# Three groups' tokens transposed through DRAM scratch and VectorE, and a new order of SyncE's queue

### Which function is being tuned?

```python
# layer 0: one of three branches, by sequence
out_nr  = gelu(x @ w1_nr + b1_nr) @ w2_nr + b2_nr
out_tsr = gelu(x @ w1_tsr + b1_tsr) @ w2_tsr + b2_tsr
h = gelu(gelu(x @ w1_sr + b1_sr) @ w2_sr + b2_sr); out_sr = h @ w3_sr + b3_sr
y = x + select(branch, out_nr, out_tsr, out_sr)
x = layernorm(y) * gamma + beta
# layer 1: one of eight experts, by sequence (128 -> 512 -> 128)
h = gelu(x @ Wi[e] + bi[e])
r = h @ Wo[e] + bo[e] + x
out = layernorm(r) * gamma1[e] + beta1[e]
```

### What was edited?

For groups 4, 5 and 6 the normalised tokens are no longer transposed by TensorE. SyncE writes `n_tok` to a DRAM scratch (`bounce_out`), reads it back with four transfers that exchange 32 by 32 blocks (`bounce_in`), VectorE transposes within the blocks into `nT` (`turn_n`, between finishing a pair and normalising the next group), and ScalarE's copy with gamma and beta reads `nT` instead of PSUM, ahead of `gelu_fin` of the next loop turn. A normalisation into a buffer of `n_tok` waits for the write to scratch instead of the transposes. SyncE's loop is written out in a new order; the experts' input weights 12 and 13 stand ahead of the first-layer weights of group 6, and 14 and 15 behind that group's blocks.

```diff
+    BOUNCED = (4, 5, 6)
...
+        n_dram = nc.dram_tensor("n_dram", [len(BOUNCED) * G, S, H], F32).ap()
+        n_blocks = sb("n_blocks", [P, len(BOUNCED), G, S])
+        nT = sb("nT", [P, G, S])
...
+            def bounce_out(n):
+                sp.wait_ge(n_ready, n * G + G)
+                sp.dma_start(n_dram[(n - 4) * G:(n - 3) * G].rearrange("n s h -> s n h"), n_tok[:, n % 2]).then_inc(n_bounced[n], 16)
+
+            def bounce_in(n):
+                sp.wait_ge(n_bounced[n], 16)
+                for b in range(P // B):
+                    cols = slice(b * B, b * B + B)
+                    sp.dma_start(n_blocks[cols, n - 4].rearrange("t n (m h) -> t (n m) h", h=B),
+                                 n_dram[(n - 4) * G:(n - 3) * G, :, cols].rearrange("n (m t) h -> t (n m) h", t=B)
+                                 ).then_inc(n_blocks_loaded[n], 16)
...
-            for g in range(NG):
-                if g + 6 < NG:
-                    load_w_first(g + 6)
-                if g > 0 and g + 2 < NG:
-                    load_w_hid((g + 2) * G, G)
-                if g + 6 < NG:
-                    load_x_blocks(g + 6)
-                if 1 <= g < NG - 1:
-                    store((g - 1) * G, G)
+            load_w_hid(3 * G, 2)
+            load_w_first(6)
+            load_x_blocks(6)
+            load_w_hid(3 * G + 2, 2)
+            bounce_out(4)
+            load_w_first(7)
+            bounce_in(4)
+            load_w_hid(4 * G, G)
+            load_x_blocks(7)
+            bounce_out(5)
+            load_w_hid(5 * G, G)
+            bounce_in(5)
+            store(0, G)
+            bounce_out(6)
+            load_w_hid(6 * G, G)
+            bounce_in(6)
+            store(G, G)
+            store(2 * G, G)
+            load_w_hid(7 * G, G)
+            for g in range(3, NG - 2):
+                store(g * G, G)
...
-                    pe.wait_ge(x1T_copied, 2 * n - 2)
-                    transpose_n(n - 1)
+                    if n - 1 not in BOUNCED:
+                        pe.wait_ge(x1T_copied, 2 * n - 2)
+                        transpose_n(n - 1)
...
             def copy_x1T(n):
-                act.wait_ge(x1T_done, 2 * n + 2)
-                nc.scalar.activation(group(x1T, n), p_t[:], ACT.Identity, bias=cols0[:, BETA:BETA + 1],
+                if n in BOUNCED:
+                    act.wait_ge(nT_turned, n - 4 + 1)
+                else:
+                    act.wait_ge(x1T_done, 2 * n + 2 if n < 4 else 10)
+                nc.scalar.activation(group(x1T, n), nT[:] if n in BOUNCED else p_t[:], ACT.Identity, bias=cols0[:, BETA:BETA + 1],
...
                     gelu_hidden(i + 2, ex[2])
+                    if n - 2 in BOUNCED:
+                        copy_x1T(n - 2)
                     gelu_fin(n)
                     gelu_hidden(i + 3, ex[3])
-                    copy_x1T(n - 1)
+                    if n - 1 not in BOUNCED:
+                        copy_x1T(n - 1)
                 else:
                     gelu_hidden(i + 1, ex[1])
                     gelu_hidden(i + 2, ex[2])
+                    if n - 2 in BOUNCED:
+                        copy_x1T(n - 2)
...
+            def turn_n(n):
+                if n - 1 in BOUNCED:
+                    dve.wait_ge(x1T_copied, 2 * n)
+                dve.wait_ge(n_blocks_loaded[n], 16 * (P // B))
+                nc.vector.transpose(flat(nT), flat(n_blocks[:, n - 4])).then_inc(nT_turned, 1)
...
             def norm0(n):
                 par = n % 2
                 if n >= 2:
-                    dve.wait_ge(x1T_done, 2 * n - 2)
+                    if n - 2 in BOUNCED:
+                        dve.wait_ge(n_bounced[n - 2], 16)
+                    else:
+                        dve.wait_ge(x1T_done, 2 * n - 2)
                     dve.wait_ge(residual_ready, n - 1)
...
                 finish_pair(2 * g, ex)
+                if n - 1 in BOUNCED:
+                    turn_n(n - 1)
                 if n < NG:
                     norm0(n)
```

More of the change, by code:

```diff
@@ L115, in conditional_then_expert_layers @@
         xT_turned = sem("xT_turned")
+        n_bounced = {n: sem(f"n_bounced{n}") for n in BOUNCED}
+        n_blocks_loaded = {n: sem(f"n_blocks_loaded{n}") for n in BOUNCED}
+        nT_turned = sem("nT_turned")
         w_in_loaded = sem("w_in_loaded")
```

### What did one profiled run look like?

The page is one execution under the profiler, slowest core; times in us unless marked ns, Lnnn a source line. Parts: engine busy times, 40 slices in busy tenths (PEclk is TensorE's granted clock), DMA queues, the critical chain, the costliest instruction groups (busy, mean ns, idle before and its releaser), DMA issues.

```text
span 100.2 us, 3179 instructions
## 1 busy us (share of the span) xinstructions
PE 92.7 (93%) x762; PEld 88.2 (88%) x762; DVE 70.8 (71%) x281; ACT 64.9 (65%) x192; POOL 60.3 (60%) x109
## 2 busy tenths in 40 slices
PE   5999999999999999999779999999999999999910
PEld 5896767999989999999679999999999999999900
DVE  2156295976561999797828948698769985978870
ACT  0736577784777989577942887588846657857600
POOL 4009946359999199659940896459607948504260
PEclk9999999999999999999999999999999999999997
DMA  2999999989999993874699899816474432030312
GB/s 54 279 290 341 171 346 380 303 299 369 407 378 338 373 238 91 230 124 114 185 268 197 189 326 352 238 49 173 142 196 128 129 120 73 0 105 7 105 52 56
DMA packets 24645, 20.56 MB, mean 205 GB/s; under 512 B 7986, under 2 KB 19506, under 8 KB 24498
## 3 DMA queue, kind: packets, MB, share of 16 engines
q1 hardware_dynamic: 24192, 20.08, 67.4%
q10 hardware_dynamic: 434, 0.27, 1.1%
HBM read 18.24 MB, written 2.10 MB: 203 GB/s over the span
## 4 chain that ended last, share of the span: by engine, by line
SPq 40%; PE 38%; issue 9%; DVE 5%; DMA 3%; POOLq 1%; POOL 1%; DVEq 0%
PE p_out L497 15%; PE p_hid L474 15%; SPq L215 10%; SPq L223 7%; SPq L201 6%; SPq L206 5%; SPq L179 4%; DMA w_hid<-in_wi_dram 3%; PE p_last L447 3%; SPq L228 2%; PE p_lo L410 2%; PE p_t L463 1%; DVE tok L803 1%; SPq L180 1%; SPq L235 1%
## 5 line engine op out<-in xcount | busy, mean ns | idle before, releaser
L647 ACT ACTIVATE hidT<-p_hid,b_hid 128x128 f32<-128x128 f32 x128 | 36.5, 371 | 14.0 <-PE p_hid L474 13.2
L474 PE MATMUL p_hid<-x1T,w_hid 128*128 128x128 f32 x256 | 34.0, 276 | 0.9 <-DMA w_hid<-in_wi_dram 0.9
L474 PEld LDWEIGHTS p_hid<-x1T,w_hid 128*128 128x128 f32 x256 | 31.1, 192 | 1.3 <-DMA w_hid<-in_wi_dram 1.2
L497 PE MATMUL p_out<-wo_sb,hidT 128*128 x200 | 26.6, 276 | 0.1
L497 PEld LDWEIGHTS p_out<-wo_sb,hidT 128*128 128x128 f32 x200 | 24.3, 192 | 0.5 <-issue 0.5
L299 POOL TENSOR_TENSOR tok<-tok,b_last 128x128 f32<-128x128 f32 x32 | 13.6, 456 | 6.0 <-PE p_hid L390 5.9
L304 POOL TENSOR_TENSOR rstd<-mv,minus_half 128x4 f32<-128x4 f32 x7 | 7.1, 1012 | 16.2 <-DVE mv L773 16.2
L328 POOL TENSOR_TENSOR rstd<-mv,minus_half 128x2 f32<-128x2 f32 x14 | 11.2, 802 | 7.0 <-DVE mv L799 6.9
L321 POOL TENSOR_TENSOR tok<-tok,bo_row 128x128 f32<-128x128 f32 x32 | 14.0, 464 | 1.2 <-DVE bo_row L844 1.2
L782 DVE TENSOR_SCALAR n_tok<-tok,mv,rstd 128x128 f32<-128x128 f32 x28 | 10.2, 427 | 1.4 <-POOL rstd L304 1.4
L763 DVE TENSOR_TENSOR tok<-p_last,tok 128x512 f32<-128x512 f32 x7 | 4.8, 686 | 8.5 <-PE p_last L447 5.0
(11 more groups left out here) (97 smaller groups left out, 115.0 us busy)
## 6 DMA issues: line engine op xcount, KB each, us to landing
w_hid<-in_wi_dram SPq DMA_DIRECT2D x32, 256.0 KB, 4.7
wo_sb<-in_wo_dram SPq DMA_DIRECT2D x1, 2048.0 KB, 10.2
tok<-in_x_dram SPq DMA_DIRECT2D x7, 256.0 KB, 4.7
out_dram<-tok SPq DMA_DIRECT2D x7, 256.0 KB, 2.7
w_first<-in_w_dram SPq DMA_DIRECT2D x20, 64.0 KB, 3.7
wo_early<-in_wo_dram SPq DMA_DIRECT2D x4, 256.0 KB, 7.1
x_blocks<-in_x_dram SPq DMA_DIRECT2D x12, 64.0 KB, 3.7
bo_row<-in_rows_dram SPq DMA_DIRECT2D x1, 512.0 KB, 7.8
```

Source lines behind the costliest of these rows:

```text
L474: mm = nc.tensor.matmul(p_hid[i % 2][:, k, :], w_hid[:, i % SLOTS, k * P:(k + 1) * P], x1T[:, i, :], start=True, stop=True)
L497: mm = nc.tensor.matmul(out_at, hidT[:, i % 2, k, :], second, start=(k == 0 and i < N - 1), stop=(k == KI - 1))
L647: nc.scalar.activation(hidT[:, i % 2, k, :], p_hid[i % 2][:, k, :], ACT.Gelu, bias=b_hid[:, bass.ds(e, 1), k]).then_inc(hidT_ready, 1)
```

### How long did it take before?

| | |
|---|---|
| median of 3 runs | 101.24 us (100.53 to 101.48) |
| the profiled execution, its own time | 101.96 us |
| the profiled execution, its span | 100.2 us |
| TensorE products, busy | 92.7 us (93% of the span), 762 instructions |
| VectorE busy | 70.8 us (71%) |
| ScalarE busy | 64.9 us (65%) |
| GpSimd busy | 60.3 us (60%) |
| DMA traffic | 20.56 MB, mean 205 GB/s |
| longest waits of TensorE | 1.1 us at the start for `nought`, 0.9 us for `w_hid`, 0.3 us "issue" |

### What was predicted before the run?

TensorE was taken to bound the kernel from 37 us on; 1.3 us from transposes and 1.2 from weights, 2.5 gross, less a wait of about 0.8, gave net about 1.8 and 99.4 us, range 98.0 to 101.0.

### What happened to the run time?

New time over old: 1.049, so slower.

The change made the kernel slower: 106.08 us median (105.43 to 106.70, 4 runs) against 101.36 us (100.53 to 104.44, 4 runs) of the kernel before in the same comparison. The ratio is 1.049, interval 1.038 to 1.061. All ratios in this document leave out executions more than 1.5% above the fastest of their kernel, so they need not equal the quotient of the medians.

The account below looks back on a forecast made before the run.

Parts of the forecast that it names:

- The gain: On TensorE: fewer transposes and input weights that arrive sooner save 2.5 us gross.
- weights that arrive in time: Group 3's experts: the 0.93 us gap before their first product and the slow restart go, together about 1.2 us.
- twelve transposes less: On TensorE: four transposes cost 0.44 us, so removing those of three groups saves 1.3 us.
- the start of group 6's round trip: Group 6's normalisation, ending near 69.0 us before the change, was taken to move forward 1.2 us.
- groups 4 and 5 have more slack: Round trips of groups 4 and 5 through scratch: more slack than group 6's; no size given.
- a wait of 0.8 us: TensorE, ahead of group 6's first expert product: about 0.8 us left if normalisation moves forward 1.2 us.
- turn and copy: Group 6, after its blocks land: VectorE's turn and ScalarE's copy together take 1.5 us.
- The strongest way to the other side: Late scratch loads stop VectorE each turn; TensorE waits over 3 us before groups 5, 6: about 102.5 us; slower: 0.10.

### Why was the prediction wrong?

The prediction was 99.4 us, faster; measured were 106.08 us, slower by 4.9% (ratio 1.049, interval 1.038 to 1.061).

**The main cause** is that the change made a loop of what had been separate steps: VectorE stops at the turn of one group until its blocks are back from scratch, and only then normalises the next group, whose own trip starts from there. With the turn moved behind the next normalisation, and nothing else changed, the kernel took 102.22 us instead of 106.08 (ratio to the kernel before 0.992 instead of 1.049), and group 6's first expert product started at 79.81 instead of 82.82 us. With all scratch transfers kept but nothing waiting for what they bring (TensorE transposing as before), it took 100.33 us (ratio 0.997), and with the new order of the queue and no scratch at all 99.96 us (ratio 0.986). So the traffic and its place in the queue were by themselves at most a small part of the price; the waits for what came back were the rest.

**The gain was seen rightly.** Forecast were 2.5 us: 1.2 from weights that arrive in time and 1.3 from twelve transposes less. The new order of the queue alone, with the transposes put back, brought 1.6 us by the medians and 1.4% by the ratio, against the 1.2 us. In the profile of the changed kernel TensorE is 2.6 us ahead when it comes to group 4's experts at 59.11 us, with eight of the twelve transposes saved. It keeps none of it: at group 5's experts it is 0.5 us behind the kernel before (71.93 against 71.39 us), and at group 6's 3.4 us (82.82 against 79.42). (In the forecast's own sum, 2.5 less 0.8 is 1.7 us and not 1.8, which changes nothing here.)

**The step that failed** is the start of group 6's round trip, with the statement that groups 4 and 5 have more slack. The forecast let group 6's normalisation end at 67.8 us, 1.2 us sooner than in the trace before, and put a wait of 0.8 us at the end. The normalisation ended at 71.9 us, 4.1 us later than that. 2.62 us of this are VectorE's wait for group 5's blocks, 0.6 us are the turn itself, and the rest is the head start of 1.2 us, which VectorE lost almost wholly in a wait of 3.15 us for group 7's blocks (until 63.07).

Group 5 had no slack for VectorE. Its trip, from the end of the normalisation to the landing, was 8.4 us by the forecast's terms (2.7 store, 2 issue, 3.7 load) and took 12.6 us (57.6 to 70.2): SyncE issued its write 2.8 us late, behind block loads, and four weight loads stood ahead of the reading back. Group 6's own trip was nearly right, at 9.2 us (71.9 to 81.1); turn and copy were forecast at 1.5 and took 1.6 us (81.10 to 82.72). The trip was priced once, for one group, and the arithmetic of the next round was left out: from turn to turn it took 14.5 and then 10.9 us, where the normalisations of the kernel before follow each other in 10.7 and 9.7 us. Here the loop was longer than the stage that it feeds, and set its pace.

**The strongest way to the other side** was named rightly in its mechanism: VectorE stops at each turn and the delays add up. Its 102.5 us were too little. Of its waits of over 3 us on TensorE, ahead of groups 5 and 6, the trace shows 2.62 us ahead of group 6's experts, and ahead of group 5's none, as TensorE had been stopped and slowed before it came there.

**Not foreseen** was the stop of group 7's first products: 1.88 us, because the loads of their blocks, now behind the reading back of group 4, landed late. It was followed by a granted clock of 0.57 from 64 to 68 us. Yet that stop is probably not a loss of its own in that execution: behind it TensorE came to group 5's experts at about the time when their data were ready (copied by 71.83, product at 71.93), and 2.62 us too early to group 6's, whose start the loop set. That part is read from the trace and not isolated by a run. With the turn moved, the stop shrank to 0.68 us as well; with group 7's loads moved ahead, the wait passed to the input weights now behind them (2.08 us), and the four runs spread from 102.56 to 106.74 us (ratio 1.016). So a part of the price may lie in the place of these loads.

**What stays open.** With the turn moved, 2.3 us are left by the medians between 102.22 us and the 99.96 us of the new order alone, though twelve transposes are saved. By the ratios, 0.992 (0.986 to 0.999) against 0.986 (0.978 to 0.993), the intervals overlap, so how much is left is not settled. The trace of an execution of 102.37 us shows TensorE waits of 0.68, 0.79 and 0.91 us for turned or copied data; whether the shorter executions, down to 99.88 us, have them too is not shown, and which placement would remove them was not tried.

### What carries over to other kernels?

Before work is moved from a full engine to a round trip through memory, follow the trip over two rounds: if the place where its result is awaited stands in an engine's queue ahead of the work that starts the next trip, the latencies add up into a loop, and the loop's length has to be held against the stage's. The Trainium skill, page "DMA: Bandwidth & Descriptors", section "Rules for kernel authors", advises to issue a DMA early, compute, and wait for its semaphore late; the runs agree, as waiting one normalisation later was worth 3.9 us by the medians (106.08 to 102.22). And in a queue that issues one transfer after another without a pause, moving one forward can hand the wait to the next: with group 7's block loads moved ahead, TensorE waited 2.08 us for the weights behind them.

### What did the runs show of the hardware?

- 7,920 more packets, most of them under 512 B, and 1.6 MB more cost 0.4 us by the medians (99.96 to 100.33 us), and 1.1% by the ratios to the kernel before (0.986 to 0.997, intervals overlapping), as long as nobody waited for them. The DMA share stood at 1.03 of the engines' time from 64 to 68 us in the changed kernel.
- A write of 256 KB from SBUF to DRAM scratch took 3.4 us from issue to landing in the median. The Trainium skill, page "DMA: Bandwidth & Descriptors", section "Anatomy of one DMA — SWDGE (gpsimd) path", says of another issuing path that most of a transfer's fixed time is the confirmation of the write, and that it is heaviest for HBM; no run here split the 3.4 us.
- After a stop of 1.88 us TensorE's granted clock was 0.57 from 64 to 68 us, so mostly the lower of its two levels, 1.2 GHz; after a stop of 2.62 us at 82.8 us it was 1.00 from 84 to 88 us. The length of a stop alone didn't tell what it cost in clock.
- The issue of four block loads took 2.0 us in some places and 4.23 us in another, with 2.69 us for one of the four (56 to 60 us, behind four weight loads of 256 KB).
